# Filler products on TensorE, a bias in three bf16 rows, and five batches of scatters moved behind the edge walk

## The edit

Four things. Each expert tile starts with two products of 128 by 128 by 512 bf16 whose result nothing reads, and each tile of both loops of the mixing with one. The bias of the mixing is split into three bf16 rows and added by one bf16 product of three rows, in place of an fp32 product of one row. Batches 15 to 19 of the sort are ranked as before, but their scatters are issued in `finish1`, behind its fetches; their places and records live in buffers that outlast the walk. To make room, `wvw` in the first stage shares the buffer of `vs`, and the early buffers hold 15 batches.

```diff
+LATE = 15
...
-        wvw = c.sb("wvw", [128, KC, D])
+        wvw = vs
...
+                flags = S.hot_hi.rearrange("p t h -> p (t h)")
+
+                def keep_streaming():
+                    for _ in range(2):
+                        pe.matmul(p_s[:, :], flags[:, 0:P], flags[:, 0:512], start=True, stop=True)
+
+                pe.wait_ge(placed, 1)
                 for i in range(ET + 2):
+                    keep_streaming()
                     if i < ET:
                         turn_rows(i)
...
+    def placed(self, n):
+
+        return self.early_place[:, n, :] if n < LATE else self.late_place[:, n - LATE, :]
...
-        bout = c.sb("bout", [1, D])
+        bout = c.sb("bout", [3, D])
+        bout3 = c.sb("bout3", [3, D], BF16)
...
             def _(pool):
-                for n in range(FIRST, NB):
+                for n in range(FIRST, LATE):
                     sort.scatter(pool, io, n)
-                sort.all_sent(pool)
...
+                flags = S.hot_hi.rearrange("p t h -> p (t h)")
+
+                def keep_streaming(bank):
+                    pe.matmul(bank[:, :], flags[:, 0:P], flags[:, 0:512], start=True, stop=True)
+
                 pe.wait_ge(raised, len(PIECES))
                 for t in range(NT):
+                    keep_streaming(p_k[5])
...
-                pe.wait_ge(lifted, 1)
+                pe.wait_ge(parted, 6)
                 for t in range(NT):
                     if t >= 3:
                         pe.wait_ge(added, t - 2)
+                    keep_streaming(p_k[1])
                     o = p_o[t % 3][0:P, 0:D]
                     for k in range(KC):
                         pe.matmul(o, S.xnT[:, k, t * P:(t + 1) * P], fold[:, k, :], start=(k == 0), stop=False)
-                    pe.matmul(o, S.ones[0:1, 0:P], bout[0:1, :], start=False, stop=True).then_inc(mult, 1)
+                    pe.matmul(o, S.ones3[:, 0:P], bout3[:, :], start=False, stop=True).then_inc(mult, 1)
...
                 v.wait_ge(rows_in, 32)
-                v.tensor_tensor(bout[:, :], bout[:, :], beta, ALU.add).then_inc(lifted, 1)
+                v.wait_ge(loaded, 4 * 16)
+                part = linker(v, parted)
+                part(v.tensor_tensor(bout[:, :], bout[:, :], beta, ALU.add))
+                exact_parts(part, v, S, bout[:, :], bout3[:, :])
...
                         bounds_check=E - 1, oob_is_err=False).then_inc(fetched[t // U], 16)
+                for n in range(LATE, NB):
+                    sort.scatter(pool, io, n)
+                sort.all_sent(pool)
```

More of the change, by code:

```diff
@@ L1259, in __init__ @@
         self.rank_in = c.sb("z_rank", [128, GB])
-        self.place_i = c.sb("z_place_i", [128, NB, GB], I32)
-        self.record = c.sb("z_record", [128, NB, GB, 2], I32)
+        self.early_place = c.sb("z_place_i", [128, LATE, GB], I32)
+        self.early_record = c.sb("z_record", [128, LATE, GB, 2], I32)
+        self.late_place, self.late_record = S.late_place, S.late_record
         self.loop_rec = c.sb("z_loop_rec", [128, HI, 2], I32)
@@ L1275, in link, with recorded @@
         v.wait_ge(self.step, self.steps)
+    def placed(self, n):
+        return self.early_place[:, n, :] if n < LATE else self.late_place[:, n - LATE, :]
+    def recorded(self, n):
+        return self.early_record[:, n, :, :] if n < LATE else self.late_record[:, n - LATE, :, :]
     def store_pad(self, sp, io):
@@ L1331, in close @@
         self.link(v, v.tensor_tensor(self.place[:, :], self.place[:, :], self.rank_in[:, :], ALU.add))
-        v.tensor_copy(self.record[:, n, :, 0], S.rsrc[:, n * GB:(n + 1) * GB])
-        v.tensor_copy(self.record[:, n, :, 1], S.rdst[:, n * GB:(n + 1) * GB])
-        self.link(v, v.tensor_copy(self.place_i[:, n, :], self.place[:, :]))
+        record = self.recorded(n)
+        v.tensor_copy(record[:, :, 0], S.rsrc[:, n * GB:(n + 1) * GB])
+        v.tensor_copy(record[:, :, 1], S.rdst[:, n * GB:(n + 1) * GB])
+        self.link(v, v.tensor_copy(self.placed(n), self.place[:, :]))
         v.sem_inc(self.ready, 1)
@@ L1362, in scatter @@
             pool.indirect_dma_start(
-                out=io["sorted"], out_offset=bass.IndirectOffsetOnAxis(ap=self.place_i[:, n, j:j + 1], axis=0),
-                in_=self.record[:, n, j, :], in_offset=None,
+                out=io["sorted"], out_offset=bass.IndirectOffsetOnAxis(ap=self.placed(n)[:, j:j + 1], axis=0),
+                in_=self.recorded(n)[:, j, :], in_offset=None,
                 bounds_check=GN - 1, oob_is_err=False).then_inc(self.sent[n % 2], 16)
@@ L1460, in layer1_graph, with layer1_edges @@
         mix1(nc, io, S, xn, sort)
-def layer1_edges(nc, io, S):
+def layer1_edges(nc, io, S, sort):
     with ExitStack() as stack:
@@ L1470, in layer1_edges @@
         attend_edges(nc, io, S, tops, ends, once)
-        finish1(nc, io, S, tops.rearrange("p n (h t) -> p n h t", h=NH), ends, once)
+        finish1(nc, io, S, tops.rearrange("p n (h t) -> p n h t", h=NH), ends, once, sort)
 class Once:
@@ L1633, in mix1 @@
         fold = c.sb("fold", [128, KC, D])
-        bo, beta = fold[:, 0, :], fold[0:1, 1, :]
+        bo, beta = fold[:, 0, :], fold[0:3, 1, :]
         names = ("loaded", "keys", "topped", "raised", "turned", "copied", "context", "dve", "small", "mult", "added",
-                 "rows_in", "lifted", "xn_out")
+                 "rows_in", "lifted", "xn_out", "parted")
         (loaded, keys, topped, raised, turned, copied, context, dve, small, mult, added,
-         rows_in, lifted, xn_out) = [c.sem(x) for x in names]
+         rows_in, lifted, xn_out, parted) = [c.sem(x) for x in names]
         with nc.Block() as block, ExitStack() as ps:
@@ L1651, in _ @@
                 sp.dma_start(wout[:, :], io["L1_mix_W_out"]).then_inc(loaded, 16)
-                sp.dma_start(bout[:, :], io["L1_mix_b_out"].rearrange("(a n) -> a n", a=1)).then_inc(loaded, 16)
-                sp.dma_start(beta, io["L1_gnn_beta"].rearrange("(a n) -> a n", a=1)).then_inc(rows_in, 16)
+                sp.dma_start(bout[:, :], io["L1_mix_b_out"].rearrange("(a n) -> a n", a=1)
+                             .to_broadcast([3, D])).then_inc(loaded, 16)
+                sp.dma_start(beta, io["L1_gnn_beta"].rearrange("(a n) -> a n", a=1)
+                             .to_broadcast([3, D])).then_inc(rows_in, 16)
                 sp.dma_start(bo, io["L1_gnn_bo"].rearrange("(a n) -> a n", a=1)
@@ L1657, in _ @@
                     sort.load_row(sp, io, n)
-                sp.wait_ge(lifted, NT + 1)
+                sp.wait_ge(lifted, NT)
                 sp.dma_start(io["xn"].rearrange("(t p) d -> p t d", p=P), xn[:, :, :]).then_inc(xn_out, 16)
@@ L1979, in _, with finish1 @@
                 v.tensor_copy(ends[:, :], sums[:, (NAG - 1) % 2, AG - 1, :])
-def finish1(nc, io, S, tops, ends, once):
+def finish1(nc, io, S, tops, ends, once, sort):
     with ExitStack() as stack:
@@ L2724, in build @@
             S.agg = cg.sb("agg", [P, NT, D + NH])
+            S.late_place = cg.sb("late_place", [128, NB - LATE, GB], I32)
+            S.late_record = cg.sb("late_record", [128, NB - LATE, GB, 2], I32)
             with ExitStack() as s0:
@@ L2745, in build @@
                 layer1_graph(nc, io, S, sort)
-            layer1_edges(nc, io, S)
+            layer1_edges(nc, io, S, sort)
         clear_semaphores(nc, S)
```

## The computation

```python
x = x + _L0_ffn_ref(_layernorm(x)[None], router_w, router_b, W1, b1, W2, b2)[0]   # experts
xn = _layernorm(x)
x = x + _L1_gnn_ref(xn, edge_index, edge_type_64, ...) \
      + _L1_mix_ref(xn[None], L1_mix_W_qkv, L1_mix_W_out, L1_mix_b_out)[0]        # walk, mixing
x = x + _L1_ffn_ref(_layernorm(x)[None], W_gat, ..., L1_ffn_edge_index)[0]        # needs sorted edges
```

## The kernel as it stood

| | before |
|---|---|
| median of 3 runs | 3015.29 us (3010.75 to 3023.79) |
| the profiled execution, its span | 3013.41 us, 3011.7 us |
| TensorE busy | 1518.3 us (50%) |
| VectorE busy | 1754.1 us (58%) |
| ScalarE busy | 1044.9 us (35%) |
| GpSimd busy | 1799.7 us (60%) |
| indirect scatters of the sort (L1362) | 260, 271.5 us busy |
| granted TensorE clock, mean | 0.633 |

### Its profile

How to read it: one execution, slowest core, us unless ns; L and a number is a source line. 1 busy time by engine, 2 the same in 40 slices (tenths; PEclk the granted TensorE clock), 3 DMA queues, 4 the chain that set the end, 5 groups by cost and what they waited for, 6 DMA issues and landing times. The chain is left out here.

```text
span 3011.7 us, 25465 instructions
## 1 busy us (share of the span) xinstructions
PE 1518.3 (50%) x6356; PEld 1057.2 (35%) x6356; DVE 1754.1 (58%) x4070; ACT 1044.9 (35%) x3114; POOL 1799.7 (60%) x1824
## 2 busy tenths in 40 slices
PE   5673457513489177583233333333314599970092
PEld 3332235413456133451222222222213467750071
DVE  6666667666544241652699999999985500001815
ACT  3443224320022011100466666666653222220031
POOL 2777647775473447277777777777743077775030
PEclk8776567655555578755555555555556599985596
DMA  7765436644255214111688888888863111110101
GB/s 234 267 207 183 145 123 222 201 135 139 83 172 168 65 56 145 50 57 45 206 279 277 272 278 277 278 279 278 277 217 96 48 13 9 10 9 8 38 18 43
DMA packets 188189, 444.87 MB, mean 148 GB/s; under 512 B 46791, under 2 KB 104433, under 8 KB 181087
## 3 DMA queue, kind: packets, MB, share of 16 engines
q0 software_dynamic: 96096, 241.88, 27.7%
q1 hardware_dynamic: 82381, 192.69, 17.6%
q10 hardware_dynamic: 9586, 8.93, 0.9%
HBM read 289.33 MB, written 164.17 MB: 151 GB/s over the span
## 5 line engine op out<-in xcount | busy, mean ns | idle before, releaser
L358 POOL DMA_INDIRECT graph_agg<-s_table,graph_src x416 | 426.5, 1025 | 215.0 <-issue 107.2
L1831 POOL DMA_INDIRECT ae_kv<-s_keys_values,graph_src x416 | 400.1, 962 | 130.9 <-issue 111.5
L1888 ACT ACTIVATE ae_kv<-ae_kv,ae_arg 128x64 f32<-128x64 f32 x1664 | 402.7, 333 | 1.7
L1362 POOL DMA_INDIRECT s_sorted<-sort_z_record,sort_z_place_i x260 | 271.5, 1044 | 135.7 <-issue 77.4
L1846 PE MATMUL ae_p_t<-ae_types_bf,ae_pick 52*64 52x512 bf16 x104 | 65.6, 631 | 516.4 <-ACT ae_hotT L1873 454.0
L2365 POOL DMA_INDIRECT a_ring<-s_gat,a_ring_i x281 | 267.2, 951 | 98.3 <-issue 83.9
L699 DVE SCALAR_TENSOR_TENSOR f_sums<-f_sums,graph_keep,graph_agg 128x256 f32<-128x256 f32 x416 | 202.2, 486 | 168.1 <-ACT graph_agg L547 156.8
L1836 POOL DMA_INDIRECT all_xnT<-s_queries,graph_pair_row x208 | 201.2, 968 | 63.4 <-issue 63.4
L1860 PE MATMUL ae_p_r<-ae_rel,ae_hotT 64*128 64x64 f32 x832 | 190.8, 421 | 76.4 <-ACT ae_hotT L1875 76.4
L547 ACT ACTIVATE graph_agg<-graph_agg,edge_w 128x256 f32<-128x256 f32 x416 | 175.2, 497 | 131.9 <-DMA graph_agg<-s_table,graph_src 131.8
L1860 PEld LDWEIGHTS ae_p_r<-ae_rel,ae_hotT 64*128 64x128 f32 x832 | 181.2, 328 | 102.2 <-ACT ae_hotT L1875 101.7
(11 more groups left out here) (603 smaller groups left out, 3414.5 us busy)
## 6 DMA issues: line engine op xcount, KB each, us to landing
s_sums<-ae_sums SPq DMA_DIRECT2D x52, 1040.0 KB, 5.6
s_sums<-f_sums SPq DMA_DIRECT2D x104, 512.0 KB, 3.0
sort_z_row<-in_edge_row SPq DMA_DIRECT2D x20, 832.0 KB, 5.0
s_queries<-in_x SPq DMA_DIRECT2D x3, 3200.0 KB, 13.4
s_slots<-e_rows SPq DMA_DIRECT2D x14, 512.0 KB
e_rows<-s_slots SPq DMA_DIRECT2D x14, 512.0 KB, 3.9
s_outs<-e_made_y ACTq DMA_DIRECT2D x14, 512.0 KB, 2.9
graph_agg<-s_table,graph_src POOLq DMA_INDIRECT x416, 3.1
```

The lines of the kernel that those rows point to most:

```text
L358: pool.indirect_dma_start(out=rows[:, n % WR, j, :], out_offset=None, in_=io["table"], in_offset=bass.IndirectOffsetOnAxis(ap=S.src[:, t:t ...
L1362: pool.indirect_dma_start(out=io["sorted"], out_offset=bass.IndirectOffsetOnAxis(ap=self.place_i[:, n, j:j + 1], axis=0), in_=self.record[ ...
L1831: pool.indirect_dma_start(out=kv[:, n % AR, j, :], out_offset=None, in_=io["keys_values"], in_offset=bass.IndirectOffsetOnAxis(ap=S.src[:, ...
L1888: ins = a.activation(part, part, ACT.Copy, scale=arg[:, n % 2, h, j + 1:j + 2])
```

## Expected

TensorE at half clock was taken to limit the expert tiles, and GpSimd's scatters to delay the walk. 3015 - 41 (experts) - 68 (earlier walk) + 4 (finish) = 2910 us; 2912 us expected, between 2890 and 2985 us.

## Measured

Change in run time: -2.8%.

The changed kernel takes 2933.26 us (median of 4 runs, 2920.74 to 2937.52) against 3018.97 us of the kernel before beside it: the ratio is 0.9721, with a 95% interval of 0.9694 to 0.9748. The profiled execution has a span of 2934.2 us, before 3011.7 us, which is 77.5 us less; the medians lie 85.7 us apart, and the four executions of the kernel before spread from 3010.75 to 3023.79 us.

The account below looks back on a forecast made before the run.

Parts of the forecast that it names:

- the forecast's own second case: Expert tiles: the fillers do not lift the clock and cost about 48 us; the kernel takes about 3000 us; chance 40%.
- The mixing: End of the mixing: with five scatter batches moved behind the walk, the walk starts 62 to 75 us earlier, taken as 68.
- the loop at 75 us at half clock and 62 us at full clock: Final loop of the mixing: short bf16 bias and filler end it near 1370 us at half clock, 1357 at full.
- The step that 54 expert tiles, sped up by the fillers, give back some 41 us: Expert tiles: two fillers lift the clock, a tile falls from 2.62 to about 1.85 us; lift put at 60%.
- The 0.5 and 0.9 us for two fillers: Expert tiles: estimated cost of two filler products a tile, 0.5 us at full clock and 0.9 us at half.
- the level that the prediction calls 1.2 GHz: TensorE in the expert tiles: half clock, shown as 0.50, at about 2.62 us a tile before the change.
- The 1.31 us: Expert tiles: a tile's time at full clock without its two fillers, which add 0.5 us.
- The step that the moved scatters end about with the stage, 4 us lost: Finish: 65 moved scatters take 84 to 89 us behind the fetch at 2308 us; next stage starts at 2396 us.
- the forecast's slow case: Whole kernel: 3045 us if the clock stays at 1.2 GHz; late scatters, about 1.9 us each, end 36 us late; slower 0.03.

## Review

### Why the prediction was right, and where a step missed

The kernel before was put at 3015 us and the change at 2912 us; it measured 2933 us beside 3019 us, so that 86 us were gained where 103 were forecast. The range of 2890 to 2985 us left out the forecast's own second case, about 3000 us, in which the fillers do not lift the clock and to which it gave 40%; it held because the clock rose. The main cause is the end of GpSimd's scatters: before, the walk could not start until they were issued, 53.9 us after the last addition of the mixing; now it starts 1.4 us after it. With that move alone, the kernel gains 41 us (ratio 0.9852, 0.9800 to 0.9905). Of the 77.5 us between the two profiled executions 52.5 are this wait, 24.3 the experts and 17.6 the final loop of the mixing; the finish takes 10.8 back, and the other stretches, each 1 to 2 us longer, some 6.

**The mixing: the mechanism right, the number in part by luck.** The prediction let the walk start 68 us earlier: the final loop, 14 to 27 us shorter, ends the stage once GpSimd no longer does, and the walk follows the loop by some 6 us. Measured from the experts' first fetch to the walk's first gather it is 68.3 us (441.2 to 373.0). In it the loop is 17.6 us shorter and the walk follows it by only 1.4 us, while the stretch ahead of the loop took 1.9 us more; that these meet 68 is luck. The reading behind the number held: the two parts do not add up by themselves. With the fillers and the short bias but the scatters in their old place, the loop gained 18.9 us and the wait behind it grew by 18.0. A shorter loop is worth its time only once the slower engine beside it no longer ends the stage.

**What shortened the final loop: the bias, hardly the fillers.** The prediction had the loop at 75 us at half clock and 62 us at full clock, counted from the folded weights. It took 71.8 us at a mean clock of 0.80. With the two loops' fillers taken out and the bias left in bf16 it took 75.4 us at 0.60, so 14 of the 17.6 us are the bias, with the rise of the clock from 0.50 to 0.60 that came with it; its fp32 product of one row had cost 1.22 us of a tile's 3.1. VectorE stands in the loop in any case: in the changed kernel TensorE waits there 9.0 us for its ranks and 7.3 us for its additions.

**The experts: the mechanism right, the term mis-sized.** The step that 54 expert tiles, sped up by the fillers, give back some 41 us failed: the stage gained 24.3 us. The tile was forecast at 1.85 us and takes 1.86 us at the full clock, of which the two fillers take 0.43 us and the rest 1.43 us, where 0.5 and 1.31 were forecast. With no filler the stage stays at 0.50 and 153.0 us, so the lift is the fillers' doing. The prediction left out that the faster TensorE would come to wait for an expert's weights. It waited for them up to 3.33 us, and the clock fell behind that wait for the last seven tiles, at 3.48 us each. That is about 11 us ((3.48 - 1.86) x 7) and 6 us of waits, the 17 us that are missing. With all weight loads after the eighth tile left out, the clock stayed at 1.00 and the stage gained 41.7 us, what had been forecast. In two other runs with the same expert stage it gained 34.7 and 21.8 us.

The 0.5 and 0.9 us for two fillers were estimates. In the kernel before, in the stretch of 0.96, one three-row bf16 product of 512 columns lasts 0.38 us while the clock is granted 1.00 (1097.4 to 1097.9 us), and 0.60 us while it is granted 0.50 (1164.5 to 1165.1 us).

```profile
1097.47 0.38 PE L1579 MATMUL p_p_qk<-p_bias,all_ones 3*128 3x512 bf16 x1
...
1164.52 0.60 PE L1579 MATMUL p_p_qk<-p_bias,all_ones 3*128 3x512 bf16 x1
```

In the changed kernel the two take 0.43 us at 1.00, 2.4 of their 1024 columns a ns, and 0.86 us at 0.50, 1.2 a ns, the level that the prediction calls 1.2 GHz. For 54 tiles the 0.86 us make 46 us, where 48 us were put. The 1.31 us is half of the 2.62 us that a tile took at 0.50; the 1.43 us measured are more than half.

Not every wait took the clock down. In the changed kernel it was 1.00 ahead of the wait of 3.33 us and 0.55 on average after it, but three waits of 0.80 to 0.95 us left it at 1.00. In the run without the mixing's fillers it was 1.00 also behind a wait of 2.49 us (942 to 958 us).

**The finish: one term left out.** The step that the moved scatters end about with the stage, 4 us lost, missed; 10.8 us were lost. The scatters were issued in 83.5 us, where 84 to 89 were forecast, and the last was issued as the other engines' work ended. But from the table's store to the next stage 12.7 us pass in place of 5.2. That is the scatters' doing: with them moved and nothing else changed it is 13.0 us, with them left in the mixing it is 5.2 us. What fills the 7.6 us more is in the trace: GpSimd's sequencer has a DRAIN at the end of the block, 7.56 us long, which begins at 2308.9 us, after the store has landed and the DMA traffic has stopped. Before, the same record ended 78 us ahead of the table's store and cost nothing. The other 3 us lie ahead of the store, which came that much later after the finish's first DMA (134.6 us for 131.4). They are hardly the scatters': in the three other runs with the scatters moved it came after 131.3 to 132.6 us. The longest step from one moved scatter to the next was 1.58 us; the 1.9 us of the forecast's slow case are what such a step took beside VectorE's ranks in the kernel before (1327.62 to 1329.51 us).

**The walk** started earlier and took 2.0 us more. The prediction had no term for it.

### What to carry to other kernels

Ask of each stage which engine leaves it last, and how long after the others: a shorter loop is worth nothing while another engine ends the stage, and work of that engine that nobody needs yet can go where it idles, if it ends well before the other engines do there: here GpSimd's way out of the block cost 7.6 us behind the last scatters. Products that only keep TensorE's clock up pay where TensorE is the limit and its data arrive ahead of it; count first what the faster engine will take from the DMA engines, because here the late loads cost 5.4 to 5.9 us of waits, and behind one wait in each of three traces the clock, and then the fillers themselves were paid at half clock, 0.86 us a tile for 0.43. A one-row fp32 bias product among larger ones was a large share of a tile, 1.22 of 3.1 us; split in three bf16 rows it went from 1.22 us at half clock to 0.39 us at half and 0.28 us at full clock.

### What was not expected of the hardware

- TensorE busy for 141 of 141 us stayed at 0.50; with two products of 512 columns a tile added, the same tiles ran at 1.00. So how busy the profile shows the engine did not tell its clock here.
- After a late load the clock did not behave the same way each time. After a wait of 3.33 us it stayed low to the end of the tiles, some 24 us; after one of 1.95 us, in the run with the scatters in their old place, it averaged 0.52 over the next 27 us and then came back. In the run without the mixing's fillers a wait of 2.49 us left the product behind it at its short length, 0.65 us, while one of 2.06 us lengthened it to 1.06 us, for about one tile. What decides between these is not shown.
- Behind the scatters at the end of the finish GpSimd's sequencer shows a DRAIN of 7.56 us, with no DMA traffic beside it, and it is as long in all four traces that have the scatters there. Behind the scatters at the end of the mixing, in the kernel before, it was 2.17 us. Why they differ is not shown.
